# Member scores in loads of 64 weight columns, transposes in tiles of 64, both between the two halves of the ring's scores

### Which function is being tuned?

```python
v = person_embed[group]                      # 512 x 48 x 256
e = v[:, iu, :] * v[:, ju, :]                # 1128 pairs of a group
h = sigmoid(einsum('bpd,dh->bph', e, W1) + b1)             # 30 hidden
a = sigmoid(einsum('bph,ho->bpo', h, W2) + b2)[..., 0]
a_hat = softmax(a, axis=1)
second = einsum('bpd,bp,d->b', e, a_hat, p)
return sigmoid(first + second) * 2.0 - 1.0   # first: a sum of one number per member
```

### Which lines change?

The scaled weights of members 0 and 1, 2 and 3, 4 and 5 of a group are laid side by side, so that one load holds 64 columns and one matmul scores two members of a group against the same other members (48, 45 and 43 columns). For that the PSUM tile of the member scores holds, in two halves of 136 columns, groups 0 and 1 and groups 2 and 3, with a member of the pair per strip of 32. Four columns of the 272 are pairs that are not wanted; they are set to -30000 ahead of the softmax. The last four quads keep the old layout. Sums and gates of members go to scratch tensors of their own in HBM, and the gates are made in pieces of 216 and 136 columns. Transposes go in tiles of 64. On TensorE the order becomes: first ring half, gates, member scores, transposes, second ring half. ScalarE takes the members' tanh before the ring's, and one semaphore now stands for both.

```diff
+    TWOS = tuple((a, a + 1 if a else 0) for a in range(0, XH, 2))
+    HALF_MEMBER = sum(G - m0 for _, m0 in TWOS)
+    BY_MEMBER = 2 * HALF_MEMBER
...
                 def transpose(to, rows, p0, p1):
 
-                    for x in range(0, P, CT):
-                        last = nc.tensor.matmul(to[x:x + CT, :], rows[:, x:x + CT], ident[:, p0:p1], start=True, stop=True)
+                    for x in range(0, P, 2 * CT):
+                        last = nc.tensor.matmul(to[x:x + 2 * CT, :], rows[:, x:x + 2 * CT], ident[:, p0:p1], start=True, stop=True)
...
                     col = 0
+                    if quad < QUADS - STEP:
+                        for a, m0 in TWOS:
+                            for half in range(2):
+                                for c in range(CH):
+                                    for odd in range(2):
+                                        t, g = 2 * half + odd, QB * at + 2 * half + odd
+                                        row = a * BG + 2 * g
+                                        two = scaled_w[:, block % 2, c, row:row + 2, :].rearrange("p x h -> p (x h)")
+                                        last = nc.tensor.matmul(
+                                            by_member[2 * CT * odd:2 * CT * (odd + 1),
+                                                      half * HALF_MEMBER + col:half * HALF_MEMBER + col + G - m0],
...
+                            col += G - m0
+                        return last
...
                     if quad >= 2:
-                        pe.wait_ge(s_read, quad - 1)
+                        pe.wait_ge(s_hidden, quad - 1)
                     pe.wait_ge(s_first_rows, quad + 1)
                     last = make_scores(quad, 0)
...
                     if quad >= 1:
                         gates_behind(quad - 1)
-                    pe.wait_ge(s_edve, quad + 1)
-                    if quad + 2 < QUADS:
-                        transpose_quad(quad + 2)
-                    pe.wait_ge(s_epool, quad + 1)
-                    make_scores(quad, 1).then_inc(s_score, 1)
                     if quad == 0:
                         pe.wait_ge(s_scaled0, CH)
...
-                        last = transpose_heads(later, c, j, MEMBER)
+                        last = transpose_heads(later, c, j, BY_MEMBER)
                     last.then_inc(s_by_member, 1)
+                    pe.wait_ge(s_edve, quad + 1)
+                    if quad + 2 < QUADS:
+                        transpose_quad(quad + 2)
+                    pe.wait_ge(s_epool, quad + 1)
+                    make_scores(quad, 1).then_inc(s_score, 1)
...
+                    act.wait_ge(s_by_member, quad + 1)
+                    nc.scalar.activation(here[:, 0:by_members], by_member[:, 0:by_members], ACT.Tanh, bias=bias1[:, :])
                     act.wait_ge(s_score, quad + 1)
-                    nc.scalar.activation(by_ring, score[:, slot, :, 0:BANK], ACT.Tanh, bias=bias1[:, :]).then_inc(s_read, 1)
-                    act.wait_ge(s_by_member, quad + 1)
-                    last = nc.scalar.activation(here[:, 0:MEMBER], by_member[:, 0:MEMBER], ACT.Tanh, bias=bias1[:, :])
+                    last = nc.scalar.activation(by_ring, score[:, slot, :, 0:BANK], ACT.Tanh, bias=bias1[:, :])
                     if heads_with(quad):
                         later, c, j = heads_with(quad)
                         r0, r1 = HEAD_TILES[j]
...
                     last.then_inc(s_hidden, 1)
...
                     if quad < QUADS - STEP:
-                        sp.dma_start(sum_rows[QB * quad:QB * (quad + 1), :], here[:, 0:PAIRS]).then_inc(s_sumout[quad % 2], 16)
+                        sp.dma_start(sum_rows[QB * quad:QB * (quad + 1), 0:RINGED], here[:, BY_MEMBER:WIDE]
+                                     ).then_inc(s_sumout[quad % 2], 16)
+                        sp.dma_start(heads_of[0][:, 2 * quad:2 * (quad + 1), :],
+                                     here[:, 0:BY_MEMBER].rearrange("r (h w) -> r h w", h=2)).then_inc(s_sumout[quad % 2], 16)
...
+                pool.wait_ge(s_late, 16 * 4)
+                for columns in MASKED:
+                    last = nc.gpsimd.memset(both[0:LATE, :, FG - 1, columns], NEVER)
+                last.then_inc(s_masked, 1)
```

More of the change, by code:

```diff
@@ L3, with group_scores_program @@
 from contextlib import ExitStack
-def group_scores_program(nc, r_group, table, p, w1, b1, w2, b2, sum_rows, gate_rows, out):
+def group_scores_program(nc, r_group, table, p, w1, b1, w2, b2, sum_rows, sum_heads, gate_rows, gate_heads, out):
     F32, I32 = mybir.dt.float32, mybir.dt.int32
@@ L49, in group_scores_program @@
     MEMBER = sum(G - 1 - a for a in range(XH))
+    TWOS = tuple((a, a + 1 if a else 0) for a in range(0, XH, 2))
+    HALF_MEMBER = sum(G - m0 for _, m0 in TWOS)
+    BY_MEMBER = 2 * HALF_MEMBER
+    SKIP = BY_MEMBER - MEMBER
+    MASKED = (slice(0, HALF_MEMBER + 1, HALF_MEMBER), slice(HALF_MEMBER + 1, HALF_MEMBER + 2)) + tuple(
+        slice(HALF_MEMBER + at, HALF_MEMBER + at + 1) for at in (G, G + G - TWOS[1][1]))
+    NEVER = -30000.0
     RING = G + ROWS
@@ L84, in group_scores_program @@
     TWO = 2
[L85 to L89, removed]
+    PIECE = -(-RINGED // QB)
+    RING_GATES = QB * PIECE
+    ROUNDS = (1, 0, 2)
+    GATE_DMAS = STEP // TWO * SEGS
+    WIDE = BY_MEMBER + RINGED
     TAIL = SEGS * CT
@@ L96, in group_scores_program @@
     assert D == CH * P and PAIRS == SEGS * SEG and GT * P == OB * G and 2 * QB * G == 3 * P and 1 + HID <= CT
-    assert RN % 2 == 0 and RINGED + MEMBER == PAIRS and BANK <= 512 and MEMBER + P <= 512 and CH * HEAD_ROWS <= 512
-    assert STEPS * STEP_B == B and TILE_ROWS == STEPS * 2 * GT and STEP // TWO * SIXTH == SEG and SIXTHS * SIXTH == PAIRS and TWO * SIXTHS == SEGS * QB and BLOCKS % 2 == 0
-    assert GATE_ROWS <= GATE_STRIDE and REST * PACK == P and BLOCKS % PACK == 0 and P == QB * BG and 2 * FG * PAIRS + MEMBER + 2 * BANK <= CH * HEAD_ROWS * CT
+    assert RN % 2 == 0 and RINGED + MEMBER == PAIRS and BANK <= 512 and BY_MEMBER + P <= 512 and CH * HEAD_ROWS <= 512
+    assert STEPS * STEP_B == B and TILE_ROWS == STEPS * 2 * GT and STEP // TWO * PIECE <= 512 and XH == 6 and RING_GATES >= 2 * BANK and BLOCKS % 2 == 0
+    assert GATE_ROWS <= GATE_STRIDE and REST * PACK == P and BLOCKS % PACK == 0 and P == QB * BG and 2 * FG * WIDE + MEMBER + 2 * BANK <= CH * HEAD_ROWS * CT
     assert ROWS_FIRST < min(ROWS_DVE + ROWS_DVE_LAST) and max(ROWS_DVE) < ROWS and FETCH_EARLY < QUADS - STEP
@@ L165, in group_scores_program @@
         scaled_w = scaled[:, :, :].rearrange("p b (c r h) -> p b c r h", c=CH, h=CT)
[L166 to L170, removed]
+        hidden = sb("hidden", [P, 2, BY_MEMBER + RING_GATES])
+        gates = sb("gates", [P, 2, STEP // TWO * PIECE])
+        both = scaled[:, 0, 0:2 * FG * WIDE].rearrange("p (a g w) -> p a g w", a=2, g=FG)
+        all_sums, all_gates = both[:, 0, :, :], both[:, 1, :, :]
+        last_hidden = scaled[:, 0, 2 * FG * WIDE:2 * FG * WIDE + MEMBER + 2 * BANK]
         last_gates = sb("last_gates", [TAIL, SEG])
@@ L206, in group_scores_program @@
         s_by_member = sem("s_by_member")
-        s_read = sem("s_read")
         s_hidden = sem("s_hidden")
@@ L217, in group_scores_program @@
         s_stat, s_last_stat, s_ratio = sem("s_stat"), sem("s_last_stat"), sem("s_ratio")
-        s_early, s_late = sem("s_early"), sem("s_late")
+        s_early, s_late, s_masked = sem("s_early"), sem("s_late"), sem("s_masked")
         s_last_sums = sem("s_last_sums")
@@ L236, in sums_out @@
             in_hbm = min(quad // 2 + 1, (QUADS - STEP) // 2)
-            return 16 * (in_hbm + SEGS * (quad // 2 + 1 - in_hbm))
+            return 16 * (2 * in_hbm + SEGS * (quad // 2 + 1 - in_hbm))
         with nc.Block() as block:
@@ L266, in _ @@
                 whole = P * (FG - 1)
+                in_hbm = ((all_gates, gate_rows, BY_MEMBER, WIDE), (all_sums, sum_rows, BY_MEMBER, WIDE),
+                          (all_gates, gate_heads, 0, BY_MEMBER), (all_sums, sum_heads, 0, BY_MEMBER))
+                heads_of = [rows.rearrange("(n o) (x w) -> (o x) n w", o=TWO, x=TWO) for rows in (sum_heads, gate_heads)]
                 def fetch(quads, steps, done, pieces):
@@ L280, in _ @@
                         fetch(quad, quad // STEP - 1, s_early,
-                              [(dst[:, 0:FG - 1, :], rows[0:whole, :].rearrange("(g p) w -> p g w", p=P))
-                               for dst, rows in ((all_gates, gate_rows), (all_sums, sum_rows))])
+                              [(dst[:, 0:FG - 1, c0:c1], rows[0:whole, 0:c1 - c0].rearrange("(g p) w -> p g w", p=P))
+                               for dst, rows, c0, c1 in in_hbm])
                     if quad == QUADS - STEP + 1:
@@ L285, in _ @@
                             sp.wait_ge(s_gateout[h], 16 * GATE_DMAS * ((STEPS - h) // 2))
-                            sp.wait_ge(s_sumout[h], 16 * (QUADS - STEP) // 2 + (16 * SEGS if h == 0 else 0))
```

(77 more changed lines are left out.)

4 lines of the change are left out of this document (2 added, 2 removed).

### What did one profiled run look like?

How to read it: one execution, slowest core, us unless ns; L and a number is a source line. 1 busy time by engine, 2 the same in 40 slices (tenths; PEclk the granted TensorE clock), 3 DMA queues, 4 the chain that set the end, 5 groups by cost and what they waited for, 6 DMA issues and landing times.

```text
span 770.8 us, 48863 instructions
## 1 busy us (share of the span) xinstructions
PE 711.5 (92%) x22520; PEld 472.6 (61%) x22520; DVE 735.4 (95%) x441; ACT 677.9 (88%) x1675; POOL 696.9 (90%) x362
## 2 busy tenths in 40 slices
PE   3798999999999999999989999999999999999895
PEld 2454666666666666666656656666666666655563
DVE  6989999999999999999999999999999999999896
ACT  3999989999998998999889889999998999999453
POOL 7997998999999999999999999999999999999884
PEclk9999999999999999999999999999999999999999
DMA  4222222222232222222222222222223222122702
GB/s 55 48 50 37 53 50 46 52 51 44 52 58 41 54 50 41 55 49 49 48 45 52 50 52 49 49 51 47 47 48 55 47 47 52 40 53 46 228 19 58
DMA packets 21892, 40.86 MB, mean 53 GB/s; under 512 B 10068, under 2 KB 13288, under 8 KB 21688
## 3 DMA queue, kind: packets, MB, share of 16 engines
q0 software_dynamic: 10368, 28.55, 21.5%
q1 hardware_dynamic: 9872, 9.19, 4.0%
q10 hardware_dynamic: 1448, 0.01, 0.1%
HBM read 33.17 MB, written 4.48 MB: 49 GB/s over the span
## 4 chain that ended last, share of the span: by engine, by line
PE 76%; ACT 10%; issue 7%; POOL 5%; DMA 1%; DVE 0%; another core or an unknown queue 0%; POOLq 0%; DVEq 0%
PE score L566 40%; PE by_member L578 18%; PE members L539 9%; ACT scaled L713 7%; PE gates_of L589 7%; POOL pairs L353 3%; PE by_member L539 2%; POOL gathered L322 2%; ACT hidden L753 1%; ACT hidden L755 1%; DMA heads_rows<-in_table_dram,heads_idx 1%; ACT ringed L703 0%; DMA raw_soon<-in_r_group_dram 0%; POOL heads_rows L336 0%; ACT ringed L704 0%
## 5 line engine op out<-in xcount | busy, mean ns | idle before, releaser
L473 DVE TENSOR_TENSOR pairs<-members,ringed 128x3696 f32<-128x3696 f32 x128 | 512.2, 4002 | 22.4 <-ACT ringed L704 12.8
L353 POOL TENSOR_TENSOR pairs<-ringed 128x1680 f32<-128x1680 f32 (+1 forms) x128 | 477.5, 3730 | 14.2 <-ACT ringed L704 6.4
L566 PE MATMUL score<-pairs,weights 128*32 128x431 f32 x4096 | 440.8, 529 | 7.6 <-issue 5.5
L713 ACT ACTIVATE scaled<-heads,weights 128x192 f32<-128x192 f32 (+1 forms) x992 | 422.2, 635 | 0.0
L578 PEld LDWEIGHTS by_member<-ringed,scaled 128*32 128x32 f32 x12288 | 173.1, 110 | 83.1 <-issue 64.5
L566 PEld LDWEIGHTS score<-pairs,weights 128*32 128x32 f32 x4096 | 144.1, 110 | 116.8 <-issue 107.6
L322 POOL DMA_INDIRECT gathered<-in_table_dram,person_idx x186 | 180.6, 971 | 38.4 <-issue 34.7
L578 PE MATMUL by_member<-ringed,scaled 128*32 128x46 f32 (+4 forms) x12288 | 181.7, 205 | 21.3 <-issue 16.4
L479 DVE TENSOR_TENSOR pairs<-members,ringed 128x1344 f32<-128x1344 f32 (+1 forms) x128 | 191.3, 1495 | 0.0
L753 ACT ACTIVATE hidden<-score,bias 128x862 f32<-128x862 f32 x127 | 127.1, 1001 | 18.3 <-PE score L566 17.9
L539 PEld LDWEIGHTS members<-ident,gathered 128*32 128x32 f32 x4096 | 115.1, 111 | 37.4 <-issue 22.2
(11 more groups left out here) (88 smaller groups left out, 92.5 us busy)
## 6 DMA issues: line engine op xcount, KB each, us to landing
gathered<-in_table_dram,person_idx POOLq DMA_INDIRECT x186, 3.6
sum_rows<-hidden SPq DMA_DIRECT2D x124, 17.6 KB
gate_rows<-gates SPq DMA_DIRECT2D x124, 11.8 KB
gate_rows<-gates SPq DMA_DIRECT2D x124, 5.9 KB
scaled<-gate_rows SPq DMA_DIRECT2D x1, 1692.0 KB, 9.7
scaled<-sum_rows SPq DMA_DIRECT2D x1, 1692.0 KB, 13.9
scaled<-gate_rows SPq DMA_DIRECT2D x1, 493.5 KB, 4.0
scaled<-sum_rows SPq DMA_DIRECT2D x1, 493.5 KB, 5.0
```

The source lines that it names most:

```text
L353: nc.gpsimd.tensor_tensor(rows_of(quad, k0, ROWS + 1 - k0), repeated(ringed[:, quad % STEP, :, XH:G], ROWS + 1 - k0), ring_from(quad, k0, ...
L473: nc.vector.tensor_tensor(rows_of(quad, 1, ROWS_FIRST), repeated(here[:, :, XH:G], ROWS_FIRST), ring_from(quad, 1, ROWS_FIRST), ALU.mult). ...
L566: last = nc.tensor.matmul(score[CT * t:CT * (t + 1), quad % 2, s, 0:BANK], weights[:, c, :], pairs[:, quad % 2, c, t, s * BANK:(s + 1) * B ...
L713: last = nc.scalar.activation(to, by, ACT.Copy, scale=weights[:, c, h:h + 1])
```

### How long did it take before?

| what | us |
|---|---|
| median of 3 runs (774.06 to 780.76) | 774.39 |
| the profiled execution: its time / its span | 772.51 / 770.8 |
| TensorE busy: matmuls / weight loads | 711.5 / 472.6 |
| VectorE busy | 735.4 |
| GpSimd busy | 696.9 |
| ScalarE busy | 677.9 |
| VectorE's products, mean of one: L473 / L476 / L479 | 4.00 / 0.32 / 1.50 |
| GpSimd's products, mean of one: L353 | 3.73 |

### What was expected?

The prediction took TensorE and VectorE to bind together. About 12 us of VectorE's waits saved, less 2 to 3 us in the tail, gave net about 9 us: 765 us, range 755 to 777.

### Faster or slower?

New time over old: 1.079, so slower.

The changed kernel takes 837.0 us (median of 4 runs, 836.4 to 838.1), the kernel before 776.8 us beside it: a ratio of 1.079, with an interval of 1.075 to 1.082. It is slower by 60 us.

What follows compares the result with a forecast made beforehand.

Steps and rivals of the forecast that it cites:

- 0.4 us a quad off TensorE: Middle quads: halving member-score and transpose loads and matmuls saves TensorE issue, estimated at 0.4 us a quad.
- some 12 us of VectorE's waits saved: Middle: most of VectorE's 12.8 us for ring copies and a little of 8.7 us for ring scores should go.
- 2 to 3 us at the end: Tail of the kernel: more pieces to fetch and masks after the late fetch give back 2 to 3 us.
- the ring copies: ScalarE, each quad: with transposes ahead of the second score, these copies fit beneath that score's 1.65 us.
- the gates' release: ScalarE releases gates only after the ring's 0.98 us tanh, hidden beneath the next 1.65 us first score unless ScalarE is late.
- floors of 1.0 and 0.73 us: TensorE, each quad: 24 member-score rounds of 45 columns cost about 1.0 us, eight transposing rounds about 0.73 us.
- the way to the other side: TensorE: 64-column loads take twice as long as 32, later gates stall 0.1 us a quad: about 785 us; slower 0.17.
- VectorE's part: Middle: VectorE binds together with TensorE; its three products take some 5.7 us a quad, limiting what reaches the end.
- about 6.0 us a quad: Middle window of 48 us, read as eight quads of about 6.0 us each before the change.
- forecast net gain of 9 us: Whole kernel: about 12 us of VectorE's waits saved, less 2 to 3 us in the tail, net about 9 us.

### Why was the prediction wrong?

Forecast was 765 us (755 to 777), from an estimate of 0.4 us a quad off TensorE and some 12 us of VectorE's waits saved, less 2 to 3 us at the end; measured was 837.0, from 776.8.

**The main cause was not in the prediction at all: the wait for the scaled weights.** Every eight quads, a block, ScalarE finishes scaling a new set of weights, which the member scores need. In the old order the member scores were TensorE's last work in a quad, so ScalarE's last scalings for a block (3.39 us behind the last tanh of the block before) were hidden beneath the ring halves, gates and transposes of the block's first quad. Moved ahead of transposes and second ring half, the member scores are reached about 2 us too early. TensorE stood 36.0 us in 16 waits, and after every second stand in the middle blocks the granted clock went to half for about 3.4 us. With the member scores put back behind the second ring half only in the quads that wait for new weights, the kernel took 789.2 us: 48 of the 60 us. With the new order alone and narrow tiles the kernel took 839.9 us, with 36.1 us of these waits. The prediction followed the ring copies across the new order, and the gates' release, but not the third thing that the moved work waits for, a wait that comes once in eight quads and shows 3.0 us in the whole profile before.

**"0.4 us a quad off TensorE" had the wrong sign.** The prediction took the streamed columns as the floor and counted the halved number of loads as saved issue. It read durations of 1.16 to 1.49 us for 96 narrow member matmuls and 0.87 us for 32 transposing ones, which run on into the next stage. From start to start these stages took 0.99 to 1.29 and 0.66 us, so the faster ones already met its floors of 1.0 and 0.73 us. Among what lay above were gaps in TensorE's work, 27.6 us in the whole kernel before; wide tiles did take these away, but lost more in the work itself. In the same order, undisturbed, gates, member scores and transposes took 3.29 us with wide tiles and 2.63 us with narrow ones. 48 wide loads take 1.48 us (31 ns each), 96 narrow ones 1.17 us (12 ns each). A load of 64 columns, in the stream of loads and matmuls, costs more than two of 32, and the first wide load behind narrow work isn't made ahead (0.70 us idle loader for 0.23). A single load lasts 140 ns for 110, so the loss lies in how closely the pairs of load and matmul follow each other; what holds the wide ones apart stays open. With the wide tiles in the old order the kernel took 814.9 us, beside 776.3 with narrow ones. The Trainium skill, page "TensorE: Matmul & The Clock Gate", section "LDWEIGHTS (loading the stationary operand)", has a load's time go by its columns; this trace agrees in direction, but 31 ns for 12 is more than double and 140 ns for 110 much less. The prediction named this as the way to the other side, a load that takes twice as long, with 785 us: near the 789.2 us without the stand, but partly by luck: it gave the gates' later release as the other half of it, and TensorE's waits for ScalarE ahead of the gates came to 3.2 us in all after the change, from 5.4 before.

**What is left without the stand, 13 us, is TensorE's pace.** With the member scores put back in the quads that wait for new weights, a quad takes 5.84 us for 5.71 before. With two thirds of the gates' matmuls left out as well, work of TensorE alone, it fell to 5.66 us and the kernel to 770.7 us, so TensorE set the pace.

**VectorE's part was read about right, but its slack was small.** Early ring copies did take away the waits for them (12.8 to 2.8 us). The "about 6.0 us a quad" counted eight quads into 48 us of the middle; a quad took 5.71 us there, so 8.4 fit, close to VectorE's own 5.7. The forecast net gain of 9 us is near the 8 us that appeared once TensorE had been relieved of two thirds of the gates, which the change itself doesn't do; that is a coincidence.

**The end of the kernel cost nothing.** From the 121st quad to the end it took 51.4 us after and 54.2 before, against the 2 to 3 us of loss forecast; the start lost 15 us up to the ninth quad. Two of the waits on scaled weights lie there, 7.1 us together, and 12 of the 15 us came back with the member scores put back where they wait for new weights.

### What carries over to other kernels?

Before work is moved ahead in an engine's order, list every wait it carries with it, the rare ones too (once in a block, once in a stage), and ask what hid each of them: a wait of 3 us in the profile before became 36 us, and 48 us of time with the clock. Fewer and wider weight loads were not less work for TensorE here: read the time from the start of a stage to the start of the next, not the count and not the duration of a merged row. Look at where loads change width: a half score took 1.58 us ahead of wide loads and 1.47 us ahead of narrow ones. Take the number of rounds in a window from their own starts.

### What did the runs show of the hardware?

Narrow tiles paid in another coin. Waits marked "issue" on TensorE's matmuls came to 27.6 us in the kernel before, and its two largest rows are

```profile
PE by_member L578 <- issue: 16.4, 29, 2.8
PE score L566 <- issue: 5.5, 4, 3.8
```

With the same narrow instructions in the new order, where gates, member scores and transposes follow each other without a score between, they came to 45 us, and to 55 us with the member scores put back at the head of each block; with wide tiles, in either order, to nothing. The instruction queue moved these (kernel before, then the changed one: packets, MB, share):

```profile
q8 instruction: 177, 2.90, 1.5%
```

```profile
q8 instruction: 112, 1.84, 0.9%
```

That is about 64 bytes for each of TensorE's 45,040 and 28,528 loads and matmuls. The three kernels with narrow tiles have 122 "issue" gaps longer than 0.3 us ahead of a matmul. In 121 of these TensorE went on 2.1 to 3.0 us after the start of the last such packet, and in the other after 3.5 us; only about one fifth of the time in these kernels lies 2.1 to 3.0 us behind a packet's start. That fits a TensorE that has used up its instructions and waits for the next packet, more often where short instructions stand close together. It was not tested by a run of its own.

Narrow and wide tiles trade places with the order: in the old order narrow wins by 38 us, in the new one without the stand wide wins by 14. The gaps match the narrow half of that: from the old order to the new one without the stand, narrow tiles lose 24 us (803.1 us beside 778.8 for the kernel before) and the gaps grow by 27. Wide tiles, which have no such gaps, gain 26 us (814.9 to 789.2); the changes of width are part of that, and no run separates the rest.

The granted clock fell to half after a stand of 2.08 us at one block head and held after one of 2.07 us at the next, in turn through the middle blocks; with wide tiles and the stand gone it did not fall in the middle at all.
